# An LSTM's output formed during its own steps, and attention's end in whole passes

### Which function is being tuned?

```python
def _L0_gnn_ref(x, edge_index, W, a_l, a_r):
    ...
    denom = jax.ops.segment_sum(ex, row, num_segments=N)
    alpha = ex / denom[row]
    msg = alpha[:, :, None] * h[col]
    out = jax.ops.segment_sum(msg, row, num_segments=N)
    return out.reshape(N, H * F)

def _L0_ffn_ref(x, W_ih, W_hh, b_ih, b_hh, W_lin, b_lin, fw_att, bw_att):
    ...
    lstm_out = _lstm(x, W_ih, W_hh, b_ih, b_hh)
    logits = jnp.einsum('bth,lh->btl', lstm_out, W_lin) + b_lin
    g = jax.lax.stop_gradient(jnp.argmax(logits, axis=-1).astype(lstm_out.dtype))[..., None]
    w = g * lstm_out
    inc = jnp.cumsum(w, axis=1)
    prefix = inc - w
    suffix = inc[:, -1:, :] - inc
    return 2.0 * lstm_out + prefix * fw_att + suffix * bw_att

...
x = x + _L0_gnn_ref(_layernorm(x, axis=-1), edge_index, L0_gnn_W, L0_gnn_a_l, L0_gnn_a_r)
x = x + _L0_ffn_ref(_layernorm(x, axis=-1)[None], ...)[0]
```

### What does the change do?

Attention's end becomes whole passes: two halves of the blocks scaled, two added to x, then 49 statistics and 49 aggregations without waits between them. The LSTM keeps h of one block only, in rows by feature, and has no history. While block b runs, the output of block b-1 is formed: TensorE makes two transposes and two logit matmuls in steps 0 to 3, two matmuls with a triangle whose rows are multiplied by the gate (the prefix inside the block) in steps 39 and 42, and two with a gated matrix of ones (the block's sum) in steps 45 and 47; ScalarE copies their four results out of PSUM; GpSimd forms the gate, the gated matrices and the terms, keeps the carry of the blocks before, and adds to x. The suffix is split into prefix terms and a term of the total, which is added to all of x behind the last step. That last stage also forms the last block's output, on VectorE, and takes the statistics of all rows. A spare block ahead of x takes what the first turn of the loop adds.

```diff
-        X = sb("X", [P, NB, D])
+        spare_and_x = sb("X", [P, NB + 1, D])
+        X = spare_and_x[:, 1:NB + 1, :]
...
                     do(v.tensor_scalar(den[:, :, :], acc[:, :, D:MW], 0.5, None, ALU.max))
                     do(v.reciprocal(den[:, :, :], den[:, :, :]))
-                    with e.Fori(0, NB) as b:
-                        c.enter(b, 5)
-                        hb = blk(acc, b)[:, 0:D].rearrange("p (h f) -> p h f", h=NHEAD)
-                        do(v.tensor_tensor(hb, hb, blk(den, b).rearrange("p (h o) -> p h o", o=1).to_broadcast([P, NHEAD, FH]), ALU.mult))
-                        c.up(v.tensor_tensor(blk(X, b), blk(X, b), blk(acc, b)[:, 0:D], ALU.add))
-                        stand(e, c.sem, c.now)
-                        row_stats(e, c, b)
-                    c.leave(NB)
+                    def scaled(b0, b1):
+                        hb = acc[:, b0:b1, 0:D].rearrange("p b (h f) -> p b h f", h=NHEAD)
+                        return v.tensor_tensor(hb, hb, den[:, b0:b1, :].rearrange("p b (h o) -> p b h o", o=1).to_broadcast([P, b1 - b0, NHEAD, FH]), ALU.mult)
+                    def added(b0, b1):
+                        return v.tensor_tensor(X[:, b0:b1, :], X[:, b0:b1, :], acc[:, b0:b1, 0:D], ALU.add)
+                    half = NB // 2
+                    c.up(scaled(0, half))
+                    c.up(scaled(half, NB))
+                    e.wait_ge(c.sem, c.now - 1)
+                    c.up(added(0, half))
+                    e.wait_ge(c.sem, c.now - 1)
+                    c.up(added(half, NB))
+                    e.wait_ge(c.sem, c.now)
+                    for b in range(NB):
+                        c.up(v.bn_stats(stats[:, b, :], X[:, b, :]))
+                    e.wait_ge(c.sem, c.now)
+                    for b in range(NB):
+                        c.up(v.bn_aggr(MV[:, b, :], stats[:, b, :]))
+                    e.wait_ge(c.sem, c.now)
                     v.tensor_scalar(rs_t[:, :], MV[:, :, 1], EPS, None, ALU.add)
-        hist = B[:, 0:N * KD].rearrange("p (t k) -> p t k", k=KD)
         st = ExitStack()
         with st:
...
-            h_rows = [sb(f"h_rows{r}", [P, P, KD], ctx=st) for r in range(2)]
+            h_rows = [sb(f"h_rows{r}", [P, KD, P], ctx=st) for r in range(2)]
...
             h_first = sem("h_first")
             h_kept = sem("h_kept")
             h_second = sem("h_second")
-            bG, bX, bPr = pb[0:4], pb[6], [pb[4], pb[5]]
-            def all_blocks(e, step, aside, begin):
+            bG, bX, bPr, bO = pb[0:4], pb[6], [pb[4], pb[5]], pb[7]
+            def all_blocks(e, step, aside, begin, output):
                 aside(0, 0, None)
                 with e.Fori(0, NB // 2) as i:
@@ -827,9 +859,79 @@
                         for u in range(P):
                             step(b, u, r)
                             aside(i * 2 + (r + 1), 1 - r, u)
+                            output(b, 1 - r, u)
                 begin(NB - 1, 0)
                 for u in range(LAST):
                     step(NB - 1, u, 0)
+                    output(NB - 1, 1, u)
+            def fetch_output(e, o, u):
+                if u == 3:
+                    e.wait_ge(l6_pe, o * 3 + 1)
+                    e.wait_ge(l6_pool, o * EMITTED + 1)
+                    s.activation(h_at[:, :], bO[:, 0:D], ACT.Copy).then_inc(l6_act, 1)
+                elif u == 6:
+                    e.wait_ge(l5_read, o + 2)
+                    s.activation(lg[:, :], bPr[0][:, P:P + 2], ACT.Copy).then_inc(l6_act, 1)
+                elif u == 44:
+                    e.wait_ge(l6_pe, o * 3 + 2)
+                    s.activation(prefix[:, :], bX[:, D:2 * D], ACT.Copy).then_inc(l6_act, 1)
+                elif u == 49:
+                    e.wait_ge(l6_pe, o * 3 + 3)
+                    s.activation(block_sum[:, :], bO[:, D:2 * D], ACT.Copy).then_inc(l6_act, 1)
+            def turn_output(e, r, u, marks_ready):
+                if u in (0, 1):
+                    ins = nc.tensor.transpose(bO[:, u * P:(u + 1) * P], h_rows[r][:, u, :], ident[:, :])
+                    if u == 1:
+                        ins.then_inc(l6_pe, 1)
+                elif u in (2, 3):
+                    ins = m(bPr[0][:, P:P + 2], h_rows[r][:, u - 2, :], wl[:, u - 2, :], start=u == 2, stop=u == 3, skip_group_check=True)
+                    if u == 3:
+                        ins.then_inc(l5_read, 1)
+                elif u in (39, 42):
+                    k = (u - 39) // 3
+                    if k == 0:
+                        marks_ready()
+                    ins = m(bX[:, D + k * P:D + (k + 1) * P], marked[:, :], h_at[:, k * P:(k + 1) * P], start=True, stop=True, skip_group_check=True)
+                    if k == 1:
+                        ins.then_inc(l6_pe, 1)
+                elif u in (45, 47):
+                    k = (u - 45) // 2
+                    ins = m(bO[:, D + k * P:D + (k + 1) * P], all_marked[:, :], h_at[:, k * P:(k + 1) * P], start=True, stop=True, skip_group_check=True)
+                    if k == 1:
+                        ins.then_inc(l6_pe, 1)
+            EMITTED, MARKS = 11, 4
+            def emit_output(e, w, c, o, x_rows, n):
+                def after_own():
+                    stand(e, c.sem, c.now)
+                stand(e, l6_act, o * 4 + 2)
+                c.up(w.tensor_tensor(lg[:, :], lg[:, :], bl[:, :], ALU.add))
+                after_own()
+                c.up(w.tensor_scalar(gate[:, :], lg[:, 0:1], lg[:, 1:2], None, ALU.is_lt))
+                after_own()
+                c.up(w.tensor_scalar(marked[:, :], later[:, :], gate[:, 0:1], None, ALU.mult))
+                c.up(w.tensor_scalar(all_marked[:, :], ones[:, :], gate[:, 0:1], None, ALU.mult))
+                c.up(w.tensor_scalar(h_by[:, :], bw_row[:, :], gate[:, 0:1], -2.0, ALU.mult, ALU.add))
+                after_own()
+                c.up(w.tensor_tensor(h_by[:, :], h_at[:, :], h_by[:, :], ALU.mult))
+                after_own()
+                c.up(w.tensor_tensor(x_rows, x_rows, h_by[0:n, :], ALU.subtract))
+                after_own()
+                stand(e, l6_act, o * 4 + 4)
+                c.up(w.tensor_tensor(prefix[:, :], prefix[:, :], carry[:, :], ALU.add))
+                after_own()
+                c.up(w.tensor_tensor(carry[:, :], carry[:, :], block_sum[:, :], ALU.add))
+                c.up(w.tensor_tensor(prefix[:, :], prefix[:, :], fw_bw[:, :], ALU.mult))
+                after_own()
+                c.up(w.tensor_tensor(x_rows, x_rows, prefix[0:n, :], ALU.add))
+                after_own()
             assert NB % 2 == 1
             AT_X, FIRST, EVERY = 4, 8, 14
...
                         stand(e, c.sem, c.now)
                         g.tensor_scalar(xn[:, :], xb[:, :], xstat[:, 0:1], xstat[:, 2:3], ALU.subtract, ALU.mult).then_inc(l5_xn, 1)
-                    def keep(b, r, n):
-                        stand(e, h_kept, b * P + n)
-                        g.tensor_copy(hist[:, bass.ds(b * P, n), :], h_rows[r][:, 0:n, :]).then_inc(l5_hist, 1)
+                    o6 = Count(l6_pool)
+                    def output(b):
+                        rows_before = spare_and_x[:, bass.ds(b, 1), :].rearrange("p b d -> p (b d)")
+                        emit_output(e, g, o6, b, rows_before, P)
+                    o6.up(g.memset(later[:, :], 1.0))
+                    e.wait_ge(o6.sem, 1)
+                    g.affine_select(out=later[:, :], in_=later[:, :], compare_op=ALU.is_ge, fill=0.0,
+                                    base=-1, pattern=[[1, P]], channel_multiplier=-1)
+                    g.memset(carry[:, :], 0.0)
                     e.wait_ge(l5_sqrt, 1)
                     begin(0, True)
                     with e.Fori(0, NB // 2) as i:
                         c.enter(i, 2)
+                        o6.enter(i, 2 * EMITTED)
                         for r in range(2):
                             begin(i * 2 + (r + 1), False)
-                            keep(i * 2 + r, r, P)
+                            output(i * 2 + r)
                     c.leave(NB // 2)
-                    keep(NB - 1, 0, LAST)
-                    e.wait_ge(l5_hist, NB + 2)
+                    o6.leave(NB // 2)
+                    output(NB - 1)
...
                     def begin(b, r):
                         stand(e, l5_xp, parts(b, GATES, 0))
-                    all_blocks(e, step, aside, begin)
+                    def output(b, r, u):
+                        turn_output(e, r, u, lambda: e.wait_ge(l6_pool, b * EMITTED + 1 + MARKS))
+                    all_blocks(e, step, aside, begin, output)
                 @block.vector
...
-                    v.memset(sig_o[:, :], 0.0).then_inc(l5_hist, 2)
+                    v.memset(spare_and_x[:, 0, :], 0.0)
+                    v.memset(h_rows[1][:, :, :], 0.0)
+                    do(v.tensor_tensor(fw_bw[:, :], fw_bw[:, :], bw_row[:, :], ALU.subtract))
+                    v.memset(sig_o[:, :], 0.0).then_inc(l5_read, 1)
...
```

(181 more changed lines are left out.)

### What does the profiler show before the change?

How to read it: one execution, slowest core, us unless ns; L and a number is a source line. 1 busy time by engine, 2 the same in 40 slices (tenths; PEclk the granted TensorE clock), 3 DMA queues, 4 the chain that set the end, 5 groups by cost and what they waited for, 6 DMA issues and landing times. The chain is left out here.

```text
span 18213.9 us, 642467 instructions
## 1 busy us (share of the span) xinstructions
PE 12288.6 (67%) x239756; PEld 9643.9 (53%) x239809; DVE 10678.6 (59%) x66370; ACT 7129.9 (39%) x37521; POOL 3462.9 (19%) x3746
## 2 busy tenths in 40 slices
PE   1129988577777777777777777777777777645566
PEld 0003355366666666666666666666666666423354
DVE  6218877655555555555555555555555555654453
ACT  0029933244444444444444444444444444210011
POOL 4777777300000000000000000000000000027722
PEclk9999988755555555555555555555555555567778
DMA  1000033200000000000000000000000000013412
GB/s 28 10 5 2 2 92 101 56 3 3 3 3 3 3 3 3 3 3 3 3 3 3 3 3 3 3 3 3 3 3 3 3 3 3 2 52 105 105 69 84
DMA packets 217642, 361.70 MB, mean 20 GB/s; under 512 B 94508, under 2 KB 151808, under 8 KB 214018
## 3 DMA queue, kind: packets, MB, share of 16 engines
q0 software_dynamic: 141456, 251.78, 5.6%
q1 hardware_dynamic: 58066, 57.37, 1.0%
q10 hardware_dynamic: 15264, 13.90, 0.2%
HBM read 272.13 MB, written 50.67 MB: 18 GB/s over the span
## 5 line engine op out<-in xcount | busy, mean ns | idle before, releaser
L933 PE MATMUL bank<-h_parts,w_lo 128*128 128x1 f16 x100000 | 4525.9, 166 | 1676.5 <-DVE h_parts L1049 1676.5
L1037 DVE TENSOR_REDUCE gate_in<-bank 128x2 f32<-128x10 f32 x25000 | 3387.4, 166 | 2708.0 <-PE bank L939 2708.0
L933 PEld LDWEIGHTS bank<-h_parts,w_lo 128*128 128x128 f16 x100000 | 3634.1, 105 | 2256.1 <-DVE h_parts L1049 2211.6
L939 PE MATMUL bank<-h_parts,w_hi 128*128 128x2 f16 x100000 | 4204.2, 166 | 0.0
L865 ACT ACTIVATE sig_f<-gate_in 128x2 f32<-128x2 f32 x6250 | 1270.6, 203 | 6100.3 <-DVE gate_in L1037 6100.3
L939 PEld LDWEIGHTS bank<-h_parts,w_hi 128*128 128x128 f16 x100000 | 3633.3, 104 | 0.0
L947 PE MATMUL bank<-xp,ident_b 128*128 128x6 bf16 x25000 | 1741.6, 178 | 1659.7 <-DVE gate_in L1037 1470.6
L947 PEld LDWEIGHTS bank<-xp,ident_b 128*128 128x128 bf16 x25000 | 1241.8, 109 | 2317.6 <-DVE gate_in L1037 2141.9
L913 POOL COPY B<-h_rows 128x256 f32 (+1 forms) x49 | 19.4, 396 | 12098.2 <-DVE h_rows L1050 12098.2
L1049 DVE TENSOR_TENSOR h_parts<-sig_o,tan_c 128x2 f16<-128x2 f32 x6250 | 1029.9, 165 | 1685.4 <-ACT tan_c L873 1685.4
L871 ACT ACTIVATE sig_o<-gate_in 128x2 f32<-128x2 f32 x6250 | 1268.9, 203 | 573.9
(11 more groups left out here) (326 smaller groups left out, 14170.6 us busy)
## 6 DMA issues: line engine op xcount, KB each, us to landing
xe<-dispatched SPq DMA_DIRECT2D x106, 128.0 KB, 2.0
expert_out<-yb ACTq DMA_DIRECT2D x106, 128.0 KB, 1.9
ar_e<-ar_table,SE POOLq DMA_INDIRECT x832
rows<-gat_table,SE POOLq DMA_INDIRECT x832
fe<-feat_table,SE POOLq DMA_INDIRECT x832
sorted_edges<-B POOLq DMA_INDIRECT x782, 2.1
gat_table<-hrow SPq DMA_DIRECT2D x49, 130.0 KB, 1.9
feat_table<-B SPq DMA_DIRECT2D x1, 6272.0 KB, 19.7
```

The lines of the kernel that those rows point to most:

```text
L933: m(bG[n][:, h * SUMS:h * SUMS + 1], w_lo[:, k, n * KD + h, :], h_parts[:, k, 0:1], start=False, stop=False, skip_group_check=True)
L939: ins = m(bG[n][:, h * SUMS:h * SUMS + 2], w_hi[:, k, n * KD + h, :], h_parts[:, k, :], start=False, stop=k == KD - 1, skip_group_check=True)
L1037: v.tensor_reduce(gate_in[:, n, :], bG[n][:, 0:KD * SUMS].rearrange("p (h c) -> p h c", c=SUMS), AX.X, ALU.add).then_inc(summed[n], 1)
```

### What were the times without the change?

| what | value |
|---|---|
| time, median of 3 runs | 18204.72 us (18203.03 to 18208.23) |
| the profiled execution's own time / its span | 18215.9 / 18213.9 us |
| busy: TensorE, VectorE, ScalarE, GpSimd | 67%, 59%, 39%, 19% of the span |
| mean granted TensorE clock | 0.619 of full speed |
| one LSTM step inside a block (from one product L1049 to the next) | 1.93 us |
| that product, `h_parts<-sig_o,tan_c`, mean of 6,250 | 165 ns |

### What was predicted before the run?

The prediction took VectorE's chains of dependent instructions, none overlapping the LSTM, to bound the kernel where the change acts. Its terms, 240 + 80 - 35, gave a gain of 285 us: 17,920 us, between 17,880 and 17,990.

### What happened to the run time?

Run time went down by 1.3%.

The changed kernel takes 17966.44 us (median of 4 runs, 17963.81 to 17969.46); the ratio to the kernel before is 0.9869, interval 0.9852 to 0.9886. That is 237.7 us less than the 18204.18 us measured beside it. The profiled execution has a span of 17967.7 us, 246.2 less than the 18213.9 of before; the profiled execution of before was 11.7 us slower than its median (18215.9 against 18204.18), so the traces show some 8 us more than the medians.

A forecast was written before the change was run, and what follows sets the result against it.

The forecast's parts named there:

- Attention's end: Stage before the LSTM: 136.3 us of looped VectorE instructions become some 54 us of passes and statistics, a gain of about 80.
- Behind the LSTM: From the last LSTM step to the next normalisation: 295.8 us become some 54 us, a gain of about 240.
- TensorE's and ScalarE's additions hide in waits: Inside the LSTM steps: eight inserted matmuls and four ScalarE copies per block should hide in waits; TensorE still waited 0.19 us.
- GpSimd's work costs the steps 25 to 40 us: Inside the LSTM steps: eleven GpSimd instructions, 8 to 11 us per block, cost 0.5 to 0.8 us a block.
- The rival that ended slower: In the LSTM: GpSimd's work stretches steps by its whole length, 540 us in all, about 18,425 us; chance of slower 0.03.

### Why was the prediction right, and which term was off?

The forecast was 17,920 us, 285 less, within 17,880 to 17,990; measured were 17966.44 us, 237.7 less. The main cause of the gain is the one named: two serial stages that no LSTM step overlapped, each bound by a chain on VectorE, were shortened. Read in the traces between the same instructions, the stage behind the LSTM went from 296.2 to 44.9 us (-251.4), attention's end from 135.9 to 47.9 (-87.9); with attention's old loop put back alone the kernel took 18054.95 us, 88.5 more. The LSTM gave back 92.6 us of that, where 35 were forecast. The two stages' 19 us over the forecast made up a third of this miss: without them the time would have been some 17,985 us, still inside the range but at its edge.

- **Attention's end, 80 us forecast, 88 measured.** The four half passes took 26.6 us, as a single pass of the same size had shown (13.2 us for 12,544 elements). The forecast took 21 us for the statistics, their time alone (427 ns each), and about 6 for the aggregations, which is not what the rows it named show: alone they take 182 ns, 8.9 us in all. Back to back they cost 329 and 68 ns, 16.1 and 3.3 us.
- **Behind the LSTM, 240 us forecast, 251 measured.** The last block's output took 8.8 us (15807.71 to 15816.49) where 12 were estimated, and statistics and aggregations again 19.4 where 27 were taken.
- **TensorE's and ScalarE's additions hide in waits: right inside a block.** With the eight matmuls and four copies left out, the steps in which GpSimd works were no shorter (82.0 us in all over the plain 1.933 us a step, against 71.4 with them). What the forecast did not see is the loop's turn: there TensorE is idle for 4.71 us in place of 3.68 before its first matmul (mean of 23 turns), with no instruction in the profile that it waits for. In that time one 16 KB load of instruction code lands before the change and two after it, the last one 1.0 us later. That made 23.5 us over 23 turns; without the inserted matmuls and copies there was one load again, and the turn was back at its old length (84.7 us over the plain step in all, 86.6 before the change).
- **GpSimd's work costs the steps 25 to 40 us: this is the step that failed, by size.** It cost 71 us (steps 6 to 11: 31.9, steps 47 to 55: 39.2). GpSimd's work itself was less than estimated: the eleven instructions took 320 us in all, 6.5 us a block where 8 to 11 were taken. But the rate was wrong. The forecast charged 0.5 to 0.8 us for 8 to 11 us of instructions, about 0.07 per us; its own sample, 0.15 us lost to a 1.22 us instruction, is 0.12, and it gave no reason for taking less. Measured were 62.5 us for the 320, 0.20 per us. The sample was an instruction of one tensor with columns of scalars, which holds VectorE only for its first 0.56 us, and it met one product. The new work has six instructions of two tensors per block, 0.72 us each, and a VectorE product of two SBUF tensors that starts inside one does not end before it: 0.44 and 0.53 us in place of 0.16, a scan 0.56 in place of 0.17. Four of the six meet one such product in every block. With GpSimd's nine wide instructions cut to one column, their number and every wait kept, the kernel took 17902.83 us, its LSTM 62.5 us less, and steps 6 to 11 lost nothing (0.2 us in all); with its six two-tensor instructions made one-tensor ones, longer (1.22 us each), it took 17927.06.
- **Where GpSimd's earlier work lay.** Before, GpSimd copied and normalised at a block's end, for every second block inside the idle time of the loop's turn. Now it normalises around step 51, in the middle of running steps. The 7.0 us left in steps 47 to 55 with one-column work are this; before, it cost 3.8 us at the block's start.

The rival that ended slower (GpSimd stretching the steps by its whole length) did not come: only a product that meets a hold waits, and 62.5 us were lost beside 320 us of instructions.

The Trainium skill's page "SBUF — State Buffer", section "SBUF: two separate sides", says that VectorE instructions with two SBUF inputs and GpSimd instructions that read SBUF take a shared pair of ports in turn, the first for its whole instruction. The trace agrees for GpSimd's instructions of two tensors and its copy of 256 columns (held products end within 0.03 us of them), and with the sum of columns read from PSUM, which is not held (0.38 us for three, as ever). It differs for instructions of one tensor with two columns of scalars: of 1.22 us only the first 0.55 to 0.59 held VectorE.

Left open: whether the length of the code or where it lies makes the second load of code at the loop's turn, and what TensorE does in the 2 us between its landing and the first matmul. The turn's length and the number of loads change together in all six kernels, but nothing was tried that changes the loads alone; and the code inserted on TensorE and on ScalarE was not taken apart.

### What carries over to other kernels?

Work moved from a stage of its own into another engine's idle time was free here only where it shared nothing with the chain that sets the time: inside a block TensorE's and ScalarE's additions were hidden, though the loop's turn grew with them; GpSimd's were not, since its wide instructions held VectorE instructions of two SBUF tensors that started inside them (62.5 us). Price such work by the instructions that can meet (how long one holds, and how often a dependent product starts in that time), not by a rate taken from other instructions: four products a block, held 0.32 us longer each, make 62.8 us over 49 blocks. A place where VectorE is idle anyway is better: every second normalisation of the kernel before lay in the loop's turn and held no product. For the output that was not tried. Many short dependent instructions in a loop are worth turning into whole passes first: 88 us came from 49 turns of five instructions, and the stage behind moved by 1.0 us.

### What was not expected of the hardware?

- A GpSimd instruction of one tensor of 256 columns with two columns of scalars holds VectorE's products of two SBUF tensors for 0.55 to 0.59 us of its 1.22, one of 128 columns with one column of scalars for 0.38 of its 0.62 (8577.70 + 0.21 - 8577.53); one of two tensors and 256 columns holds them for all of its 0.72, and a copy of 256 columns for all of its 0.40.
- A loop's turn got longer with the code in the body: with sixteen matmul calls more per iteration on TensorE (28 matmul records of some 9,400, by 228,813 in 48.8 blocks) and eight copies more on ScalarE, the step at the turn took 5.83 us in place of 4.80, mean of 23 turns, and 4.77 with those left out again. At each turn two 16 KB loads of instruction code stood in TensorE's idle time in place of one, and TensorE started again some 2.0 us after the last had landed in either case.
